# xH ahead of TH in odd steps, pair 3 in step 1, indices on chip, first loads over both queues

## The diff under test

ScalarE, in odd steps, cuts the x half (xH) before the T pair (TH); in even steps the order stays. Pair 3 is prepared at the end of step 1 rather than in step 2, where pair 4 stays alone. The eight indices are loaded once to the chip, and SyncE reads the indices of batches 1 to 7 there; the first index is read as before. The first loads are dealt over two queues: tiles 0 and 1 of the first x from ScalarE, tiles 2 and 3 from SyncE, behind tile 0 of the first T. Before the first step ScalarE and VectorE cut unit 0 of T ahead of tiles 2 and 3 of the first x. In step 1 ScalarE's load of x for batch 2 stands, in program order, behind the cut of pair 3.

```diff
--- before.py
+++ after.py
@@ -53,6 +53,7 @@
         TD_r = [sb(f"TD_r{s}", [P, 2, N, P], fp32r) for s in range(T_SETS)]
         out_sb = [sb(f"out_sb{s}", [P, N, D], fp32) for s in range(OUT_SLOTS)]
         eye = sb("eye", [P, P], fp32)
+        itok_sb = sb("itok_sb", [1, B], itok.dtype)
 
         turned = ps("turned", [P, 2, N, P])
         xH_copy = ps("xH_copy", [P, 2, D])
@@ -62,6 +63,7 @@
         last_diff = [diff[(UNITS - 1) % 2], same[UNITS % 2]]
 
         eye_step = sem("eye_step")
+        itok_loaded = sem("itok_loaded")
         x_loaded = [sem(f"x_loaded{s}") for s in range(X_SLOTS)]
         first_x_loaded = [sem(f"first_x_loaded{n}") for n in range(N)]
         T_loaded = [[sem(f"T_loaded{s}_{n}") for n in range(N)] for s in range(T_SLOTS)]
@@ -90,7 +92,7 @@
             return [2, 3] if k == 0 else []
 
         def T_pairs(k):
-            return [p for p in {0: [], 1: [2], 2: [3, 4]}.get(k, [k + 2]) if p < PAIRS]
+            return [p for p in {0: [], 1: [2, 3]}.get(k, [k + 2]) if p < PAIRS]
 
         def x_halves(k):
             return [h for h in [k + 2] if h < 2 * B]
@@ -126,9 +128,12 @@
         def load_x(eng, b, tiles=slice(0, N)):
             eng.dma_start(x_sb[b % X_SLOTS][:, tiles], x_part[b, :, tiles]).then_inc(x_loaded[b % X_SLOTS], 16)
 
-        def load_T(eng, t, b):
+        def load_first_x(eng, n):
+            eng.dma_start(x_sb[0][:, n], x_part[0, :, n]).then_inc(first_x_loaded[n], 16)
+
+        def load_T(eng, t, b, blocks):
             s = b % T_SLOTS
-            for n in range(N):
+            for n in blocks:
                 if by_pe(b * N + n):
                     eng.dma_start(T_sb[s][:, n], T_rows[bass.ds(t, 1), :, n].rearrange("a p j -> (a p) j")
                                   ).then_inc(T_loaded[s][n], 16)
@@ -141,23 +146,28 @@
         def store(eng, b, tiles, done, cols=slice(0, D)):
             eng.dma_start(out_part[b, :, tiles, cols], out_sb[b % OUT_SLOTS][:, tiles, cols]).then_inc(done, 16)
 
-        def matrix(eng, b):
-            t = eng.value_load(itok_row[0:1, bass.ds(b, 1)]) - 1
-            t = t + (t < 0) * K
-            t = t * (t > 0)
-            t = t + (t > K - 1) * (K - 1 - t)
-            return eng.snap(t, min_val=0, max_val=K - 1)
-
         @block.sync
         def _(sp):
-            for b in range(B):
-                t = matrix(sp, b)
+            def matrix(entry):
+                t = sp.value_load(entry) - 1
+                t = t + (t < 0) * K
+                t = t * (t > 0)
+                t = t + (t > K - 1) * (K - 1 - t)
+                return sp.snap(t, min_val=0, max_val=K - 1)
+
+            t = matrix(itok_row[0:1, 0:1])
+            load_T(sp, t, 0, [0])
+            for n in range(2, N):
+                load_first_x(sp, n)
+            load_T(sp, t, 0, range(1, N))
+            for n in range(N):
+                load_x(sp, 1, slice(n, n + 1))
+            sp.wait_ge(itok_loaded, 16)
+            for b in range(1, B):
+                t = matrix(itok_sb[0:1, b:b + 1])
                 if b >= T_SLOTS:
                     wait_turned(sp, (b - T_SLOTS + 1) * N)
-                load_T(sp, t, b)
-                if b == 0:
-                    for n in range(N):
-                        load_x(sp, 1, slice(n, n + 1))
+                load_T(sp, t, b, range(N))
             sp.wait_ge(sum_ready, UNITS - 1)
             store(sp, B - 1, slice(N - 2, N - 1), last_stored)
             sp.wait_ge(sum_ready, UNITS + 1)
@@ -212,14 +222,15 @@
                 for bank, cols in zip(last_diff, HALVES):
                     nc.scalar.activation(bank[:, cols], same[U % 2][:, cols], COPY, scale=-(RADIX + 1.0)).then_inc(seeded, 1)
 
-            for n in range(N):
-                act.dma_start(x_sb[0][:, n], x_part[0, :, n]).then_inc(first_x_loaded[n], 16)
+            for n in range(2):
+                load_first_x(act, n)
+            act.dma_start(itok_sb[:], itok_row).then_inc(itok_loaded, 16)
             cut_first_x(0)
             cut_first_x(1)
             copy_xH_half(0)
+            cut_T(0)
             cut_first_x(2)
             cut_first_x(3)
-            cut_T(0)
             copy_xH_half(1)
             cut_T(1)
             for k in range(PAIRS):
@@ -227,10 +238,15 @@
                 seed(2 * k)
                 for U in single_units(k)[:1]:
                     cut_T(U)
+                if k % 2:
+
+                    for h in x_halves(k):
+                        cut_x_half(h)
                 for p in T_pairs(k)[:1]:
                     cut_T_pair(p)
-                for h in x_halves(k):
-                    cut_x_half(h)
+                if k % 2 == 0:
+                    for h in x_halves(k):
+                        cut_x_half(h)
                 if k % 2 == 0 and b and b + 2 < B:
                     if b >= 2:
                         act.wait_ge(sum_ready, (b - 1) * N)
@@ -361,7 +377,6 @@
                     cut_T_pair(p)
                 sum_up(2 * k)
                 for p in T_pairs(k)[1:]:
-                    turn_pair(p)
                     cut_T_pair(p)
             for i, cols in enumerate(HALVES):
                 dve.wait_ge(last_diff_ready, i + 1)
```

## What the kernel has to compute

```python
def reference(x, itok, T):          # x: 8 x 512 x 512, T: 100 x 512 x 512, float32
    Tb = T[itok - 1]
    return x + einsum('bij,bjk->bik', Tb, x)
```

## The kernel as it stood

| what | value |
|---|---|
| median of three runs | 121.1 us |
| profiled execution, its own time | 120.19 us |
| its span in the profile | 118.4 us |
| TensorE matmul busy | 106.5 us (90%) |
| TensorE weight load busy | 88.1 us (74%) |
| VectorE busy | 79.2 us (67%) |
| GpSimd busy | 72.4 us (61%) |
| ScalarE busy | 66.3 us (56%) |
| mean granted TensorE clock | 0.986 |
| chain that ended last | TensorE 45%, VectorE 26%, GpSimd 16%, issue 9% |

### Its profile

How to read it: one execution, slowest core, us unless ns; L and a number is a source line. 1 busy time by engine, 2 the same in 40 slices (tenths; PEclk the granted TensorE clock), 3 DMA queues, 4 the chain that set the end, 5 groups by cost and what they waited for, 6 DMA issues and landing times.

```text
span 118.4 us, 1823 instructions
## 1 busy us (share of the span) xinstructions
PE 106.5 (90%) x496; PEld 88.1 (74%) x496; DVE 79.2 (67%) x89; ACT 66.3 (56%) x86; POOL 72.4 (61%) x38
## 2 busy tenths in 40 slices
PE   4999999999992599997999799979997999889970
PEld 4999888888881388885888588858885888678850
DVE  0375744656599826997689867986698669662240
ACT  1767575746717374493759375838575756711120
POOL 2002697690993958739694969496958797780000
PEclk9999999999999959999999999999999999999999
DMA  2979565585999868974798669866950044004445
GB/s 85 273 238 394 190 236 167 111 304 175 235 382 345 214 151 332 384 219 106 275 373 245 177 154 415 314 182 152 413 227 0 0 174 188 0 0 185 169 190 167
DMA packets 15994, 25.29 MB, mean 214 GB/s; under 512 B 1776, under 2 KB 11248, under 8 KB 14320
## 3 DMA queue, kind: packets, MB, share of 16 engines
q10 hardware_dynamic: 2736, 15.34, 34.8%
q1 hardware_dynamic: 13248, 9.84, 29.0%
HBM read 16.78 MB, written 8.39 MB: 213 GB/s over the span
## 4 chain that ended last, share of the span: by engine, by line
PE 45%; DVE 26%; POOL 16%; issue 9%; ACT 1%; DVEq 0%; POOLq 0%; ACTq 0%
POOL xL L265 15%; PE diff L426 12%; PE same L415 12%; DVE TL L332 11%; PE same L408 8%; DVE turned L315 6%; DVE xD L308 6%; PE turned L391 6%; PE same L382 4%; PE diff L377 3%; DVE out_sb L340 2%; ACT TH_r L201 1%; DVE out_sb L368 1%; POOL eye L259 0%; POOLq L277 0%
## 5 line engine op out<-in xcount | busy, mean ns | idle before, releaser
L265 POOL TENSOR_TENSOR xL<-x_sb,xH 128x1024 fp32r<-128x1024 f32 x14 | 33.6, 2402 | 22.1 <-ACT xH L182 22.1
L415 PE MATMUL same<-xL,TL 128*128 128x512 f32 x128 | 36.2, 397 | 4.6 <-POOL xL L265 4.6
L408 PE MATMUL same<-xH,TH_r 128*128 128x512 f32 x128 | 35.1, 395 | 2.2 <-ACT xH L182 2.2
L209 ACT ACTIVATE diff<-same 128x512 f32<-128x512 f32 x31 | 18.1, 584 | 31.4 <-PE same L415 31.4
L340 DVE TENSOR_TENSOR out_sb<-x_sb,diff 128x512 f32<-128x512 f32 x31 | 21.2, 684 | 21.2 <-PE diff L426 21.2
L426 PE MATMUL diff<-xD,TD_r 128*128 128x512 f32 x124 | 34.9, 404 | 0.0
L278 POOL TENSOR_TENSOR TD_r<-TH_r,TL 128x1024 fp32r<-128x1024 f32 x14 | 33.6, 2405 | 0.0
L415 PEld LDWEIGHTS same<-xL,TL 128*128 128x128 f32 x128 | 23.6, 188 | 11.7 <-POOL xL L265 7.1
L408 PEld LDWEIGHTS same<-xH,TH_r 128*128 128x128 f32 x128 | 24.1, 191 | 7.7 <-ACT xH L182 2.6
L426 PEld LDWEIGHTS diff<-xD,TD_r 128*128 128x128 f32 x124 | 23.3, 193 | 4.4
L308 DVE SCALAR_TENSOR_TENSOR xD<-xL,xH_copy 128x1024 fp32r<-128x1024 f32 x16 | 19.4, 1214 | 4.9 <-POOL xL L265 4.0
(11 more groups left out here) (20 smaller groups left out, 21.1 us busy)
## 6 DMA issues: line engine op xcount, KB each, us to landing
out<-out_sb ACTq DMA_DIRECT2D x7, 1024.0 KB, 5.5
x_sb<-x ACTq DMA_DIRECT2D x6, 1024.0 KB, 5.9
T_sb<-T SPq DMA_DIRECT2D x72, 64.0 KB, 2.9
T_sb<-T SPq DMA_DIRECT2D x14, 256.0 KB, 4.6
x_sb<-x ACTq DMA_DIRECT2D x4, 256.0 KB, 3.9
x_sb<-x SPq DMA_DIRECT2D x4, 256.0 KB, 6.5
out<-out_sb ACTq DMA_DIRECT2D x1, 512.0 KB, 2.7
out<-out_sb SPq DMA_DIRECT2D x1, 256.0 KB, 2.6
```

The costliest lines, as they stand in the source:

```text
L209: nc.scalar.activation(diff[U % 2][:], same[U % 2][:], COPY, scale=-(RADIX + 1.0)).then_inc(seeded, 1)
L265: nc.gpsimd.tensor_tensor(half(xL, h), x_sb[b % X_SLOTS][:, i:i + 2], half(xH, h).bitcast(fp32), ALU.subtract).then_inc(xL_ready, 2)
L408: nc.tensor.matmul(same[U % 2][:], TH_r[p][:, i, j], xH[s][:, j], start=(j == 0), stop=False)
L415: done = nc.tensor.matmul(same[U % 2][:], TL[p][:, i, j], xL[s][:, j], start=False, stop=(j == N - 1))
```

## Forecast, written ahead of the run

The prediction took TensorE, busy 90% of the span, to bound the kernel. It summed 3.3 + 1.2 + 0.8 - 0.3 = 5.0 us, so 121.1 - 5.0 = 116.1 us, range 114.3 to 118.4.

## Timing with the edit

Change in run time: -7.1%.

The changed kernel takes 112.27 us (median of four runs) against 121.05 us for the kernel before: the ratio, taken without the one of the four that took 114.79 us, is 0.929, with a 95% interval of 0.921 to 0.936. The profiled execution took 112.17 us with a span of 110.4 us, 8.0 us under the span before. Here is the page of the changed kernel: busy time, share of the span and instructions of each engine, then the granted TensorE clock in 40 slices, in tenths, then the chain that ended last.

A forecast was written before the change was run, and what follows sets the result against it.

The forecast's parts named there:

- The main cause: Odd steps: xH ahead of TH starts xH and xL about 1.03 us earlier, so five xL waits go.
- The step that failed first: Starts of five batches: each xL wait taken as 0.66 us, 3.3 us gained in all.
- The second, and the largest: Start of batch 2: of 3.5 us waited, 1.2 us back, and 0.8 us from a milder clock loss.
- The third: Program start: TH ahead of the last two cuts of the first x pushes the second TL, 0.3 us lost.
- The fourth: On-chip indices: they advance T loads that TensorE does not wait for, so nothing gained.
- The rival: Batch 2: x several us later still, TensorE stalls 5 us more, clock falls longer, near 122 us; slower by over 0.2%: 0.06.

## Looking back

### Why the prediction was right in its direction and wrong in its size

The kernel became 8.8 us faster by the medians (121.05 to 112.27 us; 8.0 us by the spans of the two profiled executions), and the prediction had 5.0 us, 116.1 us with a range of 114.3 to 118.4. Of the 3.8 us between 116.1 and 112.27 us, the start of batch 2 makes 2.3 us and the five other batch starts 1.3 us; the start of the program took 1.0 us back. The rest is no merit or fault of the mechanism: 0.4 us is a warm-up that chanced to end earlier in the profiled execution, and 0.8 us is what the medians differ more than the spans, for the gain was read from a trace of 120.19 us and taken off a median of 121.1 us.

**The main cause** was named rightly: in odd steps xH stood behind TH on ScalarE, so GpSimd made xL too late for the next batch, and TensorE waited at the start of every batch from 2 on. With only that order changed in the old kernel the time fell from 120.45 to 114.14 us; with only that order put back in the new kernel the span grew from 110.4 to 116.6 us, 6.1 us of it between the first transpose and the end. So the order is worth some 6 of the 8 us.

**The step that failed first: what one wait is worth.** The prediction took 0.66 us for each of five batch starts from the list of waits, 3.3 us. The batch period fell from 12.31 to 11.39 us, 0.92 us each and 4.6 us in all. The list counts TensorE's wait from the modelled end of the matmul before it; the weight load of the matmul that waits stands behind the same wait, and starts only when that ends. The chain of the kernel before shows it at one such wait (start, length, what):

```profile
77.44 1.81 POOL xL L265
79.25 0.04 issue
79.29 0.74 PE same L415 x2
```

and the changed kernel at the same place, one batch later:

```profile
84.36 0.91 PE same L430 x4
```

Two matmuls behind the wait take 0.74 us from their start to the next instruction; four without a wait take 0.91, two of them 0.455. The difference, 0.28 us, is the part that the list of waits leaves out: 0.65 + 0.28 = 0.93. By the starts on the timeline it falls in two: the two matmuls ahead of the wait are shown 0.61 us long, not 0.455 (0.15 us), and from the start of the two behind it to the next instruction are 0.58 us (0.13 us). TensorE's weight-load row of the same kernel had it in sight, for it waited 1.06 us each time, (7.1 - 1.8) / 5, a little more than the 0.92 us lost:

```profile
PEld same L415 <- POOL xL L265: 7.1, 6, 1.8
```

The Trainium skill, Perfetto Trace Analysis, section Tensor Engine Instruction (MATMUL, LD_WEIGHTS), says that the end of a TensorE instruction in a profile is computed and not observed; the trace agrees, with 0.61 us shown for two matmuls that take 0.455 us in a stream: 0.15 of the 0.28 us that the list leaves out.

**The second, and the largest: the start of batch 2.** The prediction expected 1.2 us back there and 0.8 us from the clock, because the load of x for batch 2 would go out late and hold xH, and xL behind it. The load was late as forecast (xH started at 30.57 us, forecast 31.3), but it held little: 2.88 us came back up to the first transpose in batch 2, and 1.40 us more as the granted clock stayed at 1.00 where it had stood at 0.50. The prediction followed the lateness to the first half of that x, which had time to spare: its xL ended at 34.18 us, and TensorE's first matmuls on xL of that batch started at 38.23 us. It did not work out when the second half's xL, the last thing that TensorE needs there, would come. That one ended at 38.91 us, 1.84 us earlier than before, since its xH is no longer behind two TH and its xL no longer behind two TD, and TensorE's weight loads waited only 0.5 us for it. The order alone gave 1.44 of the 2.88 us and left the fall of the clock; moving pair 3 alone made the span 3.5 us shorter, 1.38 us of it because the clock did not fall there. Against this stands one new wait, 0.74 us for the TL of pair 3 ahead of the next transpose, which the prediction did not see.

**The third: the start.** The prediction charged 0.3 us for TH ahead of the last two cuts of the first x; the start cost 1.27 us (9.27 to 10.54 us from the first transpose to that of pair 2). Of this, 0.57 us lie ahead of the second transpose, which waited for tile 1 of the first T, loaded behind two tiles of x over the same queue; the prediction gave the first loads nothing. The other 0.70 us are the cuts; with their old order and all else changed that stretch was 0.66 us shorter. The prediction moved only the second TL; the last xL of the first x went late too, for it took 1.79 us on VectorE beside a subtraction of GpSimd, not 0.69 us, and the second TL stood behind it.

**The fourth: the indices.** The prediction gave them nothing, as TensorE did not wait for T in the kernel before. That was true of the old pace only. With the order and pair 3 changed and the indices still read from DRAM, VectorE waited 2.4 us for a T tile of batch 3 and batch 2 took 12.60 us; with the indices on chip 11.40 us. Of this gain of 1.2 us 0.6 us was lost again just before, where ScalarE waited 0.92 us for x and not 0.30. By medians it is 112.0 against 111.4 us, which the intervals do not separate; the wait and its going are in the traces.

**What the range missed.** Both terms that were mis-sized by over 1 us lay on the gaining side, and the range allowed only 1.8 us on that side. The rival, an x of batch 2 so late that TensorE stalls 5 us, did not come: ScalarE waited 0.61 us for it.

### What to carry to other kernels

Where an engine in program order makes two operands for others, put first the one with the longer chain behind it (here xH, xL on GpSimd at 2.4 us, then TensorE), and ask of the other when it is really needed. Price a recurring stall by the period between two like marks, not by the list of waits: for TensorE the list left out 0.28 of 0.92 us. After a bottleneck goes, check the loads at the new pace: a load that nobody waited for can become the next wait.

### What the runs showed of the hardware that was not expected

- An index read from DRAM left a longer gap between SyncE's loads than one read on chip: in the kernel before, 2.9 us lay between the last T load of batch 2 and the first of batch 3 (24.89 to 27.80 us), and in the changed kernel 0.9 us (19.51 to 20.45 us), the arithmetic on the index included in both. With the order and pair 3 changed in both kernels and nothing else different, it is 4.0 us with the index in DRAM (23.87 to 27.86 us) and 1.0 us on chip (18.37 to 19.34 us).
- The granted clock fell to 0.50 in the kernel before, behind idle stretches of 2.2 and 1.3 us on TensorE; with the order alone it fell behind one of 2.1 us (0.70 from 41 to 46 us); with all but the order, one of 1.5 us at the same place was followed by 1.00 throughout that window. What decides between them is not settled by these runs.
- The first transpose starts at 8.46 to 9.36 us in the eight traces, behind a warm-up that is the same program in all of them. This 0.9 us of spread is larger than some of the differences measured here, which is why the table counts from that mark on. The warm-up's matmuls run at 4 or 5 in half a microsecond and then at 7; in the trace with the earliest first transpose (8.46 us) the step comes by 6.0 us, in that with the latest (9.36 us) after 7.0 us, and the other six lie between, in the same order as far as the rows tell. The granted clock is shown as 1.00 on both sides of the step; what sets its time is not shown.
- VectorE's subtraction for one xL of 128x512 took 1.79 us in both traces in which GpSimd's subtraction for a TD of 128x512 ran beside it, and that TD took 1.68 us; in the six others, where the two did not meet, 0.69 and 1.30 us. The meeting alone was not tested.
